# A selective-scan step's second product with B moved from VectorE to GpSimd, in a kernel that runs it beside a mixture of experts

## The diff under test

GpSimd computes du * B for state 1 of each step, right after the store of the same buffer from the step before has landed and ahead of the loads of y. A new semaphore, p1_ready, tells VectorE's scans of state 1 and SyncE's reload of du that it is done. VectorE's list has seven operations; no operation stands behind chunk 3. The gating of the y piece moves from behind chunk 5's scan to ahead of chunk 5's low half, and the low half of chunk 5 stands right behind its value, no longer at the start of chunk 6.

```diff
--- before.py
+++ after.py
@@ -787,9 +787,9 @@
     CHUNK = 3 * DM
     AHEAD = 3
 
-    SCAN = [("p", 0, 0), ("s", 0, 0), ("s", 0, 1), ("q", 0, 0), ("p", 1, 0), ("s", 1, 0), ("s", 1, 1), ("q", 1, 0)]
+    SCAN = [("p", 0, 0), ("s", 0, 0), ("s", 0, 1), ("q", 0, 0), ("s", 1, 0), ("s", 1, 1), ("q", 1, 0)]
     NS = len(SCAN)
-    STEPS = [2, 1, 1, 1, 1, 1, 1]
+    STEPS = [2, 1, 1, 0, 1, 1, 1]
     assert sum(STEPS) == NS and len(STEPS) == NF
     done = {key: n + 1 for n, key in enumerate(SCAN)}
     with ExitStack() as ctx:
@@ -843,6 +843,7 @@
         bc_in = [sem(f"bc_in{i}") for i in range(2)]
         dA_ready = sem("dA_ready")
         scan_step = sem("scan_step")
+        p1_ready = sem("p1_ready")
         y_final = sem("y_final")
         y_out = sem("y_out")
         act_sync = sem("act_sync")
@@ -927,7 +928,7 @@
                 weights(k + 1, (4,))
                 with eng.If(j > GROUP - 2):
                     with eng.If(row < ROWS - 1):
-                        eng.wait_ge(scan_step, at + done["p", 1, 0])
+                        eng.wait_ge(p1_ready, k + 1)
                         load(du, "du", row + 1).then_inc(row_in, 16)
                         eng.wait_ge(dA_ready, k * 4 + 4)
                         load(delta, "delta", row + 1).then_inc(row_in, 16)
@@ -1013,6 +1014,10 @@
                 with eng.If(k > 0):
                     outputs(k - 1)
                     added(k - 1, 1)
+                eng.wait_ge(row_in, row * 32 + 32)
+                eng.sem_inc(pool_sync, 1)
+                eng.wait_ge(bc_in[1], k * 16 + 16)
+                eng.tensor_tensor(hs[1][:, :, :], du[:, :, :], bcast(bc[1][:, 0:1, :], [P, 2, SEQ]), ALU.mult).then_inc(p1_ready, 1)
                 eng.dma_start(y_piece[:, :, :], before_piece("ud", row, j)).then_inc(y_in, 16)
                 eng.dma_start(sr_piece[:, :, :], before_piece("sr", row, j)).then_inc(y_in, 16)
                 eng.wait_ge(xg_turned, k + 2)
@@ -1276,7 +1281,10 @@
                     eng.wait_ge(h_free[i], m + 1)
                     ins = eng.tensor_tensor(hs[i][:, :, :], du[:, :, :], bcast(bc[i][:, 0:1, :], [P, 2, SEQ]), ALU.mult)
                 elif kind == "s":
-                    need("p", i, 0)
+                    if i == 0:
+                        need("p", 0, 0)
+                    else:
+                        eng.wait_ge(p1_ready, m + 1)
                     eng.wait_ge(dA_ready, m * 4 + i * 2 + c + 1)
                     ins = eng.tensor_tensor_scan(hs[i][:, c, :], dA[i][:, c, :], hs[i][:, c, :], 0.0, ALU.mult, ALU.add)
                 else:
@@ -1302,13 +1310,14 @@
                 def chunks(fs, fresh):
                     for f in fs:
                         if f == NF - 1:
-                            hidden_lo(k, f - 1)
                             turned(k + 1)
                         gate(k, f)
                         if 0 < f < NF - 1:
                             hidden_lo(k, f - 1)
                         value(k, f)
-                        if f == NF - 1:
+                        if f == NF - 2 and scan is not None:
+                            gate_piece(k)
+                        if f >= NF - 2:
                             hidden_lo(k, f)
                         if fresh:
                             if f + AHEAD < NF:
@@ -1318,8 +1327,6 @@
                         if scan is not None:
                             for n in range(sum(STEPS[:f]), sum(STEPS[:f + 1])):
                                 scan_one(scan, n)
-                            if f == NF - 2:
-                                gate_piece(k)
 
                 def work(fresh):
                     if not fresh:
```

## The program it belongs to

```python
deltaA = jnp.exp(jnp.einsum('bld,dn->lbdn', delta, A))
deltaBu = jnp.einsum('bld,bln->lbdn', delta * u, Bm)      # delta*u is "du" in the kernel
h = dA * h + dBu                                          # scan over l, for each channel d and state n (16)
y = sum over n of h * C + u * D
out = (y * silu(r)) @ W_out + xs
# experts
h = silu(ragged_dot(x_sorted, w1)) * ragged_dot(x_sorted, w3)
out_sort = ragged_dot(h, w2)
```

## Baseline

| | before |
|---|---|
| median of 3 runs | 3225.59 us (3221.18 to 3225.8) |
| profiled execution: its own time, span | 3224.85 us, 3223.4 us |
| PE busy | 2984.4 us (93%) |
| DVE busy | 2333.2 us (72%) |
| ACT busy | 1111.6 us (34%) |
| POOL busy | 792.3 us (25%) |
| mean granted TensorE clock | 0.976 of full speed |
| 1440 to 1840 us: PE, DVE, ACT, POOL busy of 400 | 383.77, 365.78, 171.55, 116.29 us |

### Its profile

How to read it: one execution, slowest core, us unless ns; L and a number is a source line. 1 busy time by engine, 2 the same in 40 slices (tenths; PEclk the granted TensorE clock), 3 DMA queues, 4 the chain that set the end, 5 groups by cost and what they waited for, 6 DMA issues and landing times. The chain is left out here.

```text
span 3223.4 us, 61672 instructions
## 1 busy us (share of the span) xinstructions
PE 2984.4 (93%) x18320; PEld 2566.9 (80%) x18321; DVE 2333.2 (72%) x3059; ACT 1111.6 (34%) x1914; POOL 792.3 (25%) x827
## 2 busy tenths in 40 slices
PE   4789999993999999999999999999999999999889
PEld 2367768662998988888988889898989898889845
DVE  3324543526898989899898998989898989954234
ACT  1212231313343434344344343434343434433200
POOL 0007100000323232322332323232323232321144
PEclk8899999996999999999999999999999999999989
DMA  6522323215687968978889796979787987862199
GB/s 242 203 85 80 117 74 115 91 59 189 177 241 197 247 181 235 244 201 239 216 221 247 197 239 178 265 179 243 205 239 179 240 248 198 234 191 85 33 318 320
DMA packets 305246, 619.96 MB, mean 192 GB/s; under 512 B 27540, under 2 KB 175508, under 8 KB 269240
## 3 DMA queue, kind: packets, MB, share of 16 engines
q0 software_dynamic: 63088, 260.20, 35.6%
q1 hardware_dynamic: 229064, 334.16, 30.9%
q10 hardware_dynamic: 13056, 25.17, 2.0%
HBM read 364.54 MB, written 254.89 MB: 192 GB/s over the span
## 5 line engine op out<-in xcount | busy, mean ns | idle before, releaser
L1078 PE MATMUL ph<-x_hi,w_hi 128*128 128x256 f32 x3944 | 1125.8, 285 | 11.0 <-DVE w_lo L1237 5.4
L1078 PE MATMUL ph<-x_lo,w_hi 128*128 128x256 f32 x3944 | 1118.2, 284 | 0.0
L1078 PE MATMUL ph<-x_hi,w_lo 128*128 128x256 f32 x3944 | 1118.0, 283 | 0.0
L1078 PEld LDWEIGHTS ph<-x_hi,w_hi 128*128 128x128 f32 x3944 | 758.3, 192 | 33.0 <-issue 8.4
L1078 PEld LDWEIGHTS ph<-x_lo,w_hi 128*128 128x128 f32 x3944 | 758.4, 192 | 10.3
L1078 PEld LDWEIGHTS ph<-x_hi,w_lo 128*128 128x128 f32 x3944 | 758.0, 192 | 0.0
L1281 DVE TENSOR_TENSOR_SCAN h_states<-dA,h_states 128x1024 f32<-128x1024 f32 x256 | 585.5, 2287 | 8.3
L1092 PE MATMUL po<-w_hi,h_hi 128*128 128x512 f32 x980 | 393.6, 402 | 79.2 <-DVE h_lo L1263 79.1
L1144 ACT ACTIVATE h_hi<-hidden 128x256 fp32r<-128x256 f32 x490 | 203.4, 415 | 716.5 <-DVE hidden L1258 711.4
L1092 PE MATMUL po<-w_lo,h_hi 128*128 128x512 f32 x980 | 388.0, 396 | 0.0
L1092 PE MATMUL po<-w_hi,h_lo 128*128 128x512 f32 x980 | 384.3, 392 | 0.0
(11 more groups left out here) (193 smaller groups left out, 3686.8 us busy)
## 6 DMA issues: line engine op xcount, KB each, us to landing
bc<-bc_d SPq DMA_DIRECT2D x130, 1024.0 KB, 6.6
ud_d<-h_states POOLq DMA_DIRECT2D x128, 1024.0 KB, 10.3
w_raw<-in_w SPq DMA_DIRECT2D x336, 256.0 KB, 7.6
ys_d<-og POOLq DMA_DIRECT2D x70, 512.0 KB, 6.4
xin<-in_x SPq DMA_DIRECT2D x8, 1024.0 KB, 9.3
xn_d<-xno ACTq DMA_DIRECT2D x8, 1024.0 KB, 9.9
xnT_d<-xnT ACTq DMA_DIRECT2D x8, 1024.0 KB, 8.4
xn_b<-xnT_d SPq DMA_DIRECT2D x4, 2048.0 KB, 9.2
```

The lines of the kernel that those rows point to most:

```text
L1078: last = eng.matmul(ph[RING4[f]][:, n * SLOTS:(n + 1) * SLOTS], w[f][:, at:at + P], x[:, c, :], start=(n == 0 and c == 0 and p == 0), stop ...
```

## Timing with the edit

The edit cost 2.3% of the run time.

The changed kernel takes 3297.66 us (3295.42 to 3299.24, 4 runs) against 3224.97 us before: ratio 1.0227, 95% interval 1.021 to 1.0245, so 73 us slower. Its profiled execution has a span of 3293.9 us and a mean granted TensorE clock of 0.963 (before 0.976).

What follows compares the result with a forecast made beforehand. It took TensorE to bound the kernel, with GpSimd's serial ring becoming too long: 1.3 us over today's step plus 0.4 us for uneven slack, times 64 is 109 us, less about 10 us; forecast 3325 us, range 3235 to 3425.

Steps and rivals of the forecast that it cites:

- GpSimd's series is nearly full, and the product makes it too long: GpSimd's serial stores, loads and gather: only 2.9 us of a 32.3 us step are waits on other engines.
- The product takes 4.2 us: The moved product on GpSimd: 4.2 us, the middle between 2.1 us for one stream and 6.2 us for three.
- The ring: GpSimd's series in each step: 29.4 us of own work and DMA plus the 4.2 us product, 33.6 us.
- the sum took off 10 us: GpSimd's state stores: landings ease as transfers spread, about 10 us less over the 64 steps.
- VectorE then waits for the first state's buffer at each step's start: At each step's start VectorE waits for GpSimd to free that buffer, and TensorE waits behind VectorE; no separate size.
- the waits for low halves (1.1 us a step): TensorE's waits for two chunks' low halves, coming a little earlier: at most 70 us gain over the 64 steps.
- The size of the cost, 109 - 10 = 99 us: Longer GpSimd step: 1.3 us plus 0.4 us for uneven slack, 1.7 x 64 = 109 us, less about 10 us.
- The strongest other way, 3175 us: Product near 2.3 us, GpSimd's slack holds it, TensorE regains most waits: 3175 us; faster was given 0.12.

## Review

### Why the prediction was right in its number and only half right in its mechanism

The main cause of the measured outcome is the product on GpSimd: with it the changed kernel takes 3297.66 us, with that one instruction left out and all waits kept 3164.59 us, so it costs 133 us. It acts in two ways at the same moment, and each is enough by itself for most of the loss: it puts 4.9 us of work into GpSimd's series of stores, loads and gather, and it stops VectorE's two-operand instructions while it runs. In the changed kernel's own trace it is the stops that are seen: VectorE is held 3.6 us a step, while in 30 steps of the middle of the stage it waits only 7.9 us for a piece that GpSimd's series delivers, and not at all for a state's buffer. The steps from kernel to kernel are 3225 - 27 (reordering alone: 3198.45 us) - 34 (no second product anywhere: 3164.59 us) + 133 = 3297 us; they add up to the measured 3297.66 us because each starts where the last one ends.

- *GpSimd's series is nearly full, and the product makes it too long.* Shown. Before, GpSimd waited for other engines 2.9 us in a step of 32.3 us; after, 0.93 us in one of 33.8 us. With memsets in the product's place, 5.3 us a step against the product's 4.9, which read nothing and hold nobody, the kernel took 3281.82 us, 117 us over the one without the product.
- *The product takes 4.2 us.* Mis-sized: 4.86 us on average over the 64 steps (4.51 to 5.88 us). The Trainium skill (GPSIMD Engine Reference, section 3.1) states 4497 ns for a float32 tensor_tensor of 2048 elements per partition; the shortest in this trace, 4506 ns, agrees.
- *The ring, which is that series once around without its waits on other engines, becomes 29.4 + 4.2 = 33.6 us.* Too long. The step of 33.8 us less 0.93 us of waits leaves 32.8 us, 3.4 us more than before, although the product takes 4.9 us: each of the two stores landed in 9.9 us instead of 10.3 us, and the copy of the indices went from 967 to 282 ns. Easier landings are thus some 50 us over 64 steps, where the sum took off 10 us.
- *VectorE then waits for the first state's buffer at each step's start.* Wrong for this kernel. Its product for the first state waited for GpSimd's release 11.7 us in 31 steps before and not at all after. This step of the prediction failed; that VectorE, held elsewhere, came later than the buffer is the likely reason. It does wait for the ring where nothing holds it: 31.0 us on that release, and 88.2 us on the series in all, in 30 steps with the memsets.
- *What the prediction left out: the hold.* A low half that started 0.27 us behind GpSimd's product lasted 4.60 us instead of 0.42 and ended with it. VectorE was busy 2431.4 us, against 2197.9 us in the kernel without the product: 233.5 us, or 3.6 us a step, of standing inside instructions, since VectorE's work is the same in both. With GpSimd's series relieved by stores of half the size, so that it waited 4.6 us a step on other engines and VectorE waited for it 1.7 us in 30 steps, the kernel still took 3284.36 us; with no product but the squaring of a tile, read as both operands, in GpSimd's spare time, 3428.16 us. The prediction said that the product is off VectorE; in fact 2.29 us of work a step was exchanged for stops of 3.6 us a step. The Trainium skill (SBUF — State Buffer, "Who interferes with whom") states that a VectorE instruction with two SBUF inputs contends with a GpSimd instruction that reads SBUF, not with one that only writes it. The traces agree on both: 4.60 us beside the product, 0.42 us beside a memset.
- *The two costs aren't added.* Series alone +117 us (with 5.3 us of memsets), hold alone about +120 us (3284.36 against 3164.59; the first has half stores and the second whole ones, and half stores without the product were not run), both together +133 us. The likely reading is that the series runs on while VectorE is held, and that a VectorE which is late anyway has no wait for the series left. That each removal alone gives back only 13 to 16 us is the same fact seen from the other side.
- *The gain of the other half wasn't booked.* The prediction named the waits for low halves (1.1 us a step) and put no gain in the sum. Moving chunk 5's low half and the gating, with both products on VectorE, was worth 27 us: TensorE's waits fell from 35.3 to 23.8 us in 1000 us. The forecast of 3325 us was 27 us over the measured time.
- *The size of the cost, 109 - 10 = 99 us, was luck.* With the reordering in both kernels, moving the product cost 3297.66 - 3198.45 = 99 us, the very number of the sum. But the sum reached it with a series that is 0.8 us a step too long, through a wait that the changed kernel doesn't have, and without the hold.
- *The strongest other way, 3175 us.* It needed a product near 2.3 us that holds nobody. The kernel without the product at all came to 3164.59 us, so that was the right size of the prize.
- *A cost that wasn't named: TensorE's clock.* Behind a wait of 3.78 us for a held low half the granted clock of that 10 us window was 0.83, so part of it was spent at 1.2 GHz instead of 2.4. Over the whole span the mean went from 0.976 to 0.963 and the same 18320 matmuls were busy 38 us longer, of a loss of 73 us; how much of that loss is the clock's isn't shown. That TensorE's longer waits bring the clock down is read from that window and from the profiled executions of all kernels here: 0.976 to 0.978 in the three that took 3226 us or less, 0.958 to 0.963 in the five slower ones; no run changed the clock by itself.

### What to carry to other kernels

Before work is moved to an idle engine, count that engine's list in a step as a closed series, a ring: own work plus the landings that it waits for. Only its waits on other engines are free, here 2.9 us of 32.3 us, although GpSimd was 25% busy. Then ask what the moved instruction shares with the engine that it relieves: a 2.3 us product became 4.9 us on GpSimd and stopped VectorE for most of that. And where two causes run at the same time, undoing one gives back little (13 to 16 us of 133 us here); take out both, then each alone.

### What the runs showed of the hardware

- The hold shows as duration, not as a wait: a 0.42 us low half lasted 4.60 us, and a 2.28 us product with C lasted 6.53 us. It goes the other way too: with half stores, a product that GpSimd started while VectorE ran one of its own lasted 6.07 us instead of 4.5. The kernel before shows it too: GpSimd's copy of two columns of indices takes 0.18 us at its shortest and lasted 2.29 us beside a scan of VectorE, a two-operand instruction, which ended 0.03 us later. First GpSimd, then VectorE, kernel before:

```profile
2325.80 2.29 POOL L958 COPY ids_now<-ids 128x2 uint32 x1 [3.59 <-PE px L1060]
```

```profile
2325.83 2.29 DVE L1281 TENSOR_TENSOR_SCAN h_states<-dA,h_states 128x1024 f32<-128x1024 f32 x1
```

- Stops of like length cost unlike amounts: with GpSimd's product at the start of its list, 3.6 to 4.0 us of hold a step went with a loss of 120 to 133 us over 64 steps; with the squaring behind the first state's store, where it mostly stopped chunk 5's low half, 4.6 us a step went with one of 264 us. The place is the likely reason; no run moved it alone.
- GpSimd's squaring of one tile (the same operand twice, in place) took 4.0 us for 2048 columns where the product of two tiles took at least 4.5 us, and four pieces of 512 columns took from 5.4 to 10.5 us together, 7.0 us in the mean of the stretch.
- Halving an accumulating store from 1 MB to 512 KB cut its landing only from 9.9 to 7.8 us.
